# Two token pair buffers, a left ring of three, a new VectorE order in the second phase, weight group 1 in two parts, and last steps block by block

## The diff under test

The token pairs get two buffers (`x_blk` grows from two blocks to four, with a semaphore for each), and their gathers, cuts and transposes are issued at other places. The left ring of fc2 shrinks from four to three. In the second phase the items of VectorE and ScalarE stand in another order: ScalarE does the fc2 step's own two roundings ahead of the item, the four row additions of slab 0 are put in two pairs, and product slots are prepared in the order T1, T2, B21, T3. In group 0, VectorE's work is written out in an order of its own, `keep_warm(28)` becomes 2 and 12, weight group 1 is rounded and subtracted in two parts, and `p1(1)` comes later. The last three fc2 steps run block by block.

```diff
+    FIRST_ORDER = (B11, B21, T2, T3, T1, T4, B22)
+    NEXT_ORDER = (B11, T1, T2, B21, T3, T4, B22)
...
-        h_lo = sb("h_lo", [P, 4, SLAB], F32R)
+        h_hi = sb("h_hi", [P, 3, SLAB], F32R)
+        h_lo = sb("h_lo", [P, 3, SLAB], F32R)
         s2 = sb("s2", [P, SLAB])
         s3 = sb("s3", [P, SLAB])
-        x_blk = sb("x_blk", [P, 2, D])
+        x_blk = sb("x_blk", [P, 4, D])
         x_turned = sb("x_turned", [P, SB, Q, P])
         rows = sb("rows", [P, SB, D])
         b2_bc = sb("b2_bc", [P, D])
         x0_rows = h1[:, 0:2 * SB, :]
...
                 sp.dma_start(w2_raw[:, N % 3, :], w2_rows[row:row + P, :]).then_inc(w2_in[N % 3], 16)
 
             def cut_x(V):
-                sp.wait_ge(cut_out, 16 * (V + 1))
+                sp.wait_ge(cut_out[V % 2], 16 * (V // 2 + 1))
                 for bb in range(2):
-                    load_cut(sp, x_blk[:, bb, :], slots_dram[V % 2, bb], cut_in)
+                    load_cut(sp, x_blk[:, V % 2 * 2 + bb, :], slots_dram[V % 2, bb], cut_in[V % 2])
 
             load_w1(0)
...
             cut_x(0)
+            cut_x(1)
...
                 for g in range(GROUPS):
                     G, N = e * GROUPS + g, e * STEPS + 2 * g
-                    if not last and g == (2 if e else 3):
-                        cut_x(4 * e + 2)
+                    if e == 0 and g == 4:
+                        cut_x(2)
+                    if not last and g == (2 if e else 5):
+                        cut_x(4 * e + 3)
+                    if e < E - 2 and g == (5 if e else 7):
+                        cut_x(4 * e + 4)
...
                     if G + 3 < E * GROUPS:
                         load_w1(G + 3)
-                    if e == 0 and g == 0:
-                        cut_x(1)
-                    if not last and g == (4 if e else 5):
...
-                if V:
-                    pool.wait_ge(cut_T, 2 * V)
+                if V >= 2:
+                    pool.wait_ge(cut_T, 2 * (V - 1))
+                to = x_blk[:, V % 2 * 2:V % 2 * 2 + 2, :]
                 for bb in range(2):
                     at = (V + 4) * 2 + bb
                     pool.indirect_dma_start(
-                        x_blk[:, bb, :], None, x_rows,
+                        to[:, bb, :], None, x_rows,
                         bass.IndirectOffsetOnAxis(ap=gather_row[:, at:at + 1], axis=0)).then_inc(blk_in[bb], 16)
                 for bb in range(2):
                     pool.wait_ge(blk_in[bb], 16 * (V + 1))
-                pool.dma_start(slots_dram[V % 2].rearrange("b p d -> p b d"), x_blk[:, :, :]).then_inc(cut_out, 16)
+                pool.dma_start(slots_dram[V % 2].rearrange("b p d -> p b d"), to).then_inc(cut_out[V % 2], 16)
...
             pool.wait_ge(out_init, 16 * CHUNKS)
             gather_x(0)
             load_b2(0)
+            gather_x(1)
             pool.wait_ge(gates_stored, 16)
             gather_gates(0)
             gather_rows(0)
...
+            def w1_high_parts(part):
+
+                act.wait_ge(w1_T, 4)
+                if part == 0:
+                    act.activation(w1c_hi[:, 1, 0:3, :], w1t[:, 1:4, :], ACT.Copy).then_inc(w1a_hi_ready, 1)
+                else:
+                    act.wait_ge(w1_sums, 8)
+                    act.activation(w1c_hi[:, 1, 3:7, :], w1t[:, 4:8, :], ACT.Copy).then_inc(w1_hi_ready, 1)
...
             act.wait_ge(out_init, 16 * CHUNKS)
-            w1_high(1)
+            w1_high_parts(0)
             for u in range(4):
                 act.wait_ge(x_T, 2 * (u + 1))
                 first_term(xth[:, 4 * u, :], lambda i: yfull[:, i, u * UNIT:(u + 1) * UNIT])
+                if u == 0:
+                    w1_high_parts(1)
...
-                    act.wait_ge(p2_done, G + 1)
-                    if N >= 4:
-                        await_step(act, N - 4)
-                    act.activation(h_hi[:, N % 4, :], ps[:, BANK_C11, :], ACT.Relu).then_inc(h_hi_ready, 1)
                     if G == 0:
                         y_high(0, T4, 4, y21)
-                        y_high(0, B22, 0, y22)
-                    w2_high(N)
+                    act.wait_ge(p2_done, G + 1)
+                    if N >= 3:
+                        await_step(act, N - 3)
+                    act.activation(h_hi[:, N % 3, :], ps[:, BANK_C11, :], ACT.Relu).then_inc(h_hi_ready, 1)
+                    if G:
+                        w2_high(N)
                     act.wait_ge(p7_done, G + 1)
                     if G:
                         act.wait_ge(h_ready, N - (HT if g == 0 else 0))
                     act.activation(s3[:, :], running(G), ACT.Copy).then_inc(s3_ready, 1)
+                    if G == 0:
+                        y_high(0, B22, 0, y22)
+                        w2_high(N)
                     w2_high(N + 1)
...
+                            seed_eo(0, b)
                     act.wait_ge(p4_done, G + 1)
-                    if N >= 3:
-                        await_step(act, N - 3)
-                    act.activation(h_hi[:, (N + 1) % 4, :], running(G), ACT.Relu, bias=odd_bias).then_inc(h_hi_ready, 1)
+                    if N >= 2:
+                        await_step(act, N - 2)
+                    act.activation(h_hi[:, (N + 1) % 3, :], running(G), ACT.Relu, bias=odd_bias).then_inc(h_hi_ready, 1)
                     act.wait_ge(c22_done, G + 1)
                     act.activation(s3[:, :], running(G), ACT.Relu, bias=odd_bias).then_inc(c21_kept, 1)
...
@@ -569,28 +598,29 @@
                         seed_eo(2 * e + 1, 2)
                         act.wait_ge(c21_kept, GROUPS * (e + 1))
                         seed_eo(2 * e + 1, 3)
+                    await_step(act, N - 3)
+                    act.activation(h_hi[:, N % 3, :], h1[:, tile, :], ACT.Relu).then_inc(h_hi_ready, 1)
+                    w2_high(N)
...
                             seed_eo(2 * e + 2, b)
-                    await_step(act, N - 4)
-                    act.activation(h_hi[:, N % 4, :], h1[:, tile, :], ACT.Relu).then_inc(h_hi_ready, 1)
-                    w2_high(N)
 
         @block.vector
...
                 dve.tensor_tensor(w1c_lo[:, G % 2, :, :], w1t[:, 1:8, :], w1c_hi[:, G % 2, :, :].bitcast(F32),
                                   ALU.subtract).then_inc(w1_ready, 1)
 
+            def w1_low_parts(part):
+                if part == 0:
+                    dve.wait_ge(w1a_hi_ready, 1)
+                    dve.tensor_tensor(w1c_lo[:, 1, 0:3, :], w1t[:, 1:4, :], w1c_hi[:, 1, 0:3, :].bitcast(F32),
+                                      ALU.subtract).then_inc(w1a_ready, 1)
+                else:
+                    dve.wait_ge(w1_hi_ready, 2)
+                    dve.wait_ge(w1a_ready, 1)
...
                     dve.wait_ge(yt_done, 4 * e + 1)
                     dve.tensor_tensor(y12, y22, y12, ALU.subtract).then_inc(yt_done, 1)
                 if n == 3:
                     dve.wait_ge(yt_done, 4 * e + 2)
-                    dve.wait_ge(yc_ready, 7 * e + B21 + 1)
+                    dve.wait_ge(yc_ready, y_ready(e, B21))
                     dve.tensor_tensor(y21, y21, y11, ALU.subtract).then_inc(yt_done, 1)
 
...
                 dve.wait_ge(h_hi_ready, N + 1)
-                dve.scalar_tensor_tensor(h_lo[:, N % 4, :], full, 0.0, h_hi[:, N % 4, :].bitcast(F32), ALU.max, ALU.subtract
+                dve.scalar_tensor_tensor(h_lo[:, N % 3, :], full, 0.0, h_hi[:, N % 3, :].bitcast(F32), ALU.max, ALU.subtract
                                          ).then_inc(h_ready, 1)
...
@@ -846,7 +889,7 @@
             sum_w1(1, 0)
             sum_w1(1, 1)
             sum_w1(1, 2)
-            w1_low(1)
+            w1_low_parts(0)
             rotate_ps(0)
...
+            keep_c22(0, b1T[:, 1:2])
             y_low(0, B22, y22)
-            turn_x(0)
-            dve.wait_ge(b1_kept, 1)
+            w1_low_parts(1)
+            dve.wait_ge(p2_done, 1)
+            low_of(0, ps[:, BANK_C11, :])
+            keep_c12(0, b1T[:, 0:1])
+            w2_low(0)
+            w2_low(1)
+            low_of_c21(1)
...
+                        continue
                     bias = [b1T[:, e * HT + t:e * HT + t + 1] for t in (2 * g, 2 * g + 1)]
                     dve.wait_ge(p2_done, G + 1)
                     low_of(N, ps[:, BANK_C11, :])
...
+                    item = g if e else g - 2
                     if not last:
-                        if g == lag:
...
-                        if lag < g < 4 + lag:
-                            rotate(e + 1, 0, g - lag)
...
+                        if 1 <= item <= 3:
+                            rotate(e + 1, 0, item)
...
                             turn_x(4 * e + 3)
-                        if g > 5 + lag:
...
+                    keep_c22(G, bias[1])
+                    if G == 1:
+                        w1_low(G + 1)
...
                     w2_low(N + 1)
-                    if not last and g == 3 + lag:
+                    if not last and item == 3:
                         turn_x(4 * e + 2)
...
+                    if G == 1:
```

(133 more changed lines are left out.)

128 lines of the change are left out of this document (67 added, 61 removed).

## The program it belongs to

```python
x_right = hamilton(x_filtered, q_right_conj)
x_rotated = hamilton(q_left_n, x_right)
...
scores = jax.nn.softmax(xf @ gate_w.T, axis=-1)
topv, topi = jax.lax.top_k(scores, 2)
...
de = disp.reshape(E, cap, Dm)                                   # 8 x 1024 x 512
h = jax.nn.relu(jnp.einsum('ecd,ehd->ech', de, fc1_w) + fc1_b)  # 8 x 1024 x 2048
eo = jnp.einsum('ech,ehd->ecd', h, fc2_w) + fc2_b
out = x + jnp.sum(gathered * (gates * w)[:, :, None], axis=1)
```

## Baseline

| what | before |
|---|---|
| median of 3 runs, us | 1480.78 |
| the profiled execution's own time, us | 1480.76 |
| its span in the trace, us | 1479.0 |
| TensorE matmul busy, us (share of the span) | 1393.7 (94%) |
| VectorE busy, us | 1074.4 (73%) |
| ScalarE busy, us | 707.3 (48%) |
| TensorE busy in 110-150 us, us | 30.60 of 40.00 |
| TensorE busy in 240-290 us, us | 45.45 of 50.00 |
| TensorE busy in each 170 us from 320 to 1170 us, us | 166.99 to 167.38 |
| one round of fc2's weights to `w2_hi` (ScalarE, 128x512), mean ns | 623 |
| one subtraction to `w2_lo` (VectorE, 128x512), mean ns | 683 |
| one subtraction to `h_lo` from `h1` (VectorE, 128x512), mean ns | 685 |
| granted TensorE clock, mean over the span | 0.974 |

### Profiler output for the unedited kernel

One profiled execution on the slowest core, in us unless ns is written; L12 is line 12 of the kernel. 1 busy time (PEld: TensorE's weight loads), 2 busy tenths in 40 slices (PEclk: granted clock), 3 DMA queues, 4 the chain that ended last, 5 costly groups with the idle time before them and its releaser, 6 DMA issues. The chain is left out here.

```text
span 1479.0 us, 17990 instructions
## 1 busy us (share of the span) xinstructions
PE 1393.7 (94%) x6123; PEld 1128.6 (76%) x6123; DVE 1074.4 (73%) x1632; ACT 707.3 (48%) x1072; POOL 369.2 (25%) x322
## 2 busy tenths in 40 slices
PE   7557999999999999999999999999999999999996
PEld 5335887778878788778878788778877788788885
DVE  6886768777686768867687868867786868865553
ACT  5334445444464445544554545644555545544442
POOL 1062201550034210550034310542023400420021
PEclk9659999999999999999999999999999999999999
DMA  8464555575647564575646655575646744453232
GB/s 302 191 139 107 119 105 120 172 181 112 126 116 203 117 132 104 172 181 112 125 109 199 136 114 114 172 178 114 129 102 185 151 108 79 151 137 68 50 110 81
DMA packets 452141, 200.45 MB, mean 136 GB/s; under 512 B 398816, under 2 KB 401001, under 8 KB 450130
## 3 DMA queue, kind: packets, MB, share of 16 engines
q1 hardware_dynamic: 429922, 132.27, 40.1%
q0 software_dynamic: 22128, 67.03, 14.5%
HBM read 159.50 MB, written 39.98 MB: 135 GB/s over the span
## 5 line engine op out<-in xcount | busy, mean ns | idle before, releaser
L1041 PE MATMUL ps<-w_hi,h_hi 128*128 128x512 f32 x960 | 377.5, 393 | 14.6 <-DVE w_lo L754 14.5
L1042 PE MATMUL ps<-w_lo,h_hi 128*128 128x512 f32 x960 | 374.4, 390 | 0.0
L1018 PE MATMUL ps<-yc_hi,w1c_hi 128*128 128x512 f32 x896 | 352.2, 393 | 15.6 <-DVE h L889 8.7
L1019 PE MATMUL ps<-yc_lo,w1c_hi 128*128 128x512 f32 x896 | 350.2, 391 | 0.0
L1020 PE MATMUL ps<-yc_hi,w1c_lo 128*128 128x512 f32 x896 | 350.1, 391 | 0.0
L1046 PE MATMUL ps<-w_hi,h_lo 128*128 128x512 f32 x960 | 256.6, 389 | 0.0
L1041 PEld LDWEIGHTS ps<-w_hi,h_hi 128*128 128x128 f32 x960 | 180.6, 188 | 63.8 <-DVE w_lo L754 26.8
L1018 PEld LDWEIGHTS ps<-yc_hi,w1c_hi 128*128 128x128 f32 x896 | 169.1, 189 | 57.9 <-DVE h L889 8.3
L1046 PEld LDWEIGHTS ps<-w_hi,h_lo 128*128 128x128 f32 x960 | 180.2, 188 | 37.7
L1042 PEld LDWEIGHTS ps<-w_lo,h_hi 128*128 128x128 f32 x960 | 180.5, 188 | 36.9
L1020 PEld LDWEIGHTS ps<-yc_hi,w1c_lo 128*128 128x128 f32 x896 | 169.1, 189 | 35.6
(11 more groups left out here) (162 smaller groups left out, 1520.4 us busy)
## 6 DMA issues: line engine op xcount, KB each, us to landing
w_raw<-in_L_ffn_fc_w SPq DMA_DIRECT2D x256, 256.0 KB, 2.9
w_raw<-in_L_ffn_fc_w SPq DMA_DIRECT2D x512, 64.0 KB
slots_dram<-x_blk POOLq DMA_DIRECT2D x28, 512.0 KB, 3.3
x_blk<-slots_dram SPq DMA_DIRECT2D x224, 64.0 KB
out<-x_all SPq DMA_DIRECT2D x8, 1024.0 KB, 13.1
x_all<-in_x SPq DMA_DIRECT2D x7, 1024.0 KB, 13.7
b_bc<-in_L_ffn_fc_b POOLq DMA_DIRECT2D x8, 256.0 KB, 3.8
x_all<-in_x SPq DMA_DIRECT2D x4, 256.0 KB, 3.8
```

Of the source, the lines that this page charges most:

```text
L1018: pe.matmul(bank, hi, yc_hi[:, y, q, :], start=first and q == 0, stop=False, skip_group_check=True)
L1019: pe.matmul(bank, hi, yc_lo[:, y, q, :], start=False, stop=False, skip_group_check=True)
L1041: pe.matmul(eo_s[:, b, :], h_hi[:, c, blk], w2_hi[:, w, :], start=False, stop=False, skip_group_check=True)
L1042: pe.matmul(eo_s[:, b, :], h_hi[:, c, blk], w2_lo[:, w, :], start=False, stop=False, skip_group_check=True)
```

## Measured

New time over old: 0.9848, so faster.

After the change the kernel takes 1457.6 us (median of four runs, 1455.72 to 1459.35) against 1480.59 us (1479.81 to 1480.95): a ratio of 0.9848, 95% interval 0.9836 to 0.986, 23.0 us less. The profiled execution took 1457.3 us, with a span of 1455.5 us. TensorE's busy time went from 1393.7 to 1385.2 us and its share from 94% to 95%.

What follows compares the result with a forecast made beforehand. TensorE was taken to bound the kernel from about 112 us to its end, so only its idle time or useless matmuls could be won. Start 11.5, second phases 7 and end 2 were summed to 20 us: 1460.5 us, range 1452 to 1471.

Steps and rivals of the forecast that it cites:

- the start: First groups: fewer useless matmuls, shorter VectorE work and a second token buffer were to gain 11 to 12 us.
- the second phases: TensorE's 14.5 us of waiting for fc2's low weights: roundings first and halved row additions were to return 7 us.
- the end: After the last matmul: block-by-block additions and scatters save about 4 us, new idle time costs about 2; net 2 us.
- its slow side: Rings three deep and token cuts ahead of weight loads: 0.3 us at each of 112 fc2 steps, 34 us, giving 1501 us.
- the late transpose: VectorE stood 8.62 us at a transpose whose buffer was reloaded late; a second buffer removes it, 6.4 us for TensorE.
- the useless matmuls: Before the first group: 28 matmuls take 6.5 us and end after slot T2 is ready; halving them starts it earlier.
- VectorE's chain: Ahead of the first group: weight group 1's rounding and subtraction in parts get up to 2.9 us shorter.
- its doubt: At the start: the sum could fall short where the new start waits for the gathered tokens.
- the moved `p1(1)`: At the start: the moved p1 and the subtraction were to add 1 us, taken off the gain.
- the size of the tail: Last scatter starts 5.5 us after the last additions at 1465.69 us; with one addition and scatter left, about 4 us less.
- The new wait in front: Before the last steps: operands needed two steps earlier, roundings and subtraction making about 2 us of new idle time.
- The ring of three costs nothing: In the second phases: the left ring of three costs nothing, as the weights' ring of three already ties ScalarE.

## Looking back

### Why the prediction was right, and where its terms were off

The forecast was 1460.5 us with a range of 1452 to 1471; measured were 1457.6 us. TensorE sets the time from 112 us on, and what came back was its idle time. (Full pace means 43.52 us for the sixteen fc2 steps of a second phase, as the last expert runs them; a loss is what a second phase takes beyond that. Items are the pieces of the next expert's preparation; cuts are the DMAs that reload gathered tokens in blocks.) Of its three terms the start was sized well, the second phases too small, and the end had the wrong sign. (Their sum is 20.5 us and not the 20 that was written.) That the total came out within 3 us is in part luck: the second phases gave 4 us more than forecast and the end 4 us less, and the second phases' gain is what was left after about 10 us were given back in a way that the forecast had put on its slow side.

**The main cause of the measured outcome** is in two nearly equal halves. The start, up to the last fc2 step of expert 0's first slab, became 12.7 us shorter (245.48 to 232.74 us), of which the second pair buffer gives most: with the two buffers and the ring of three as the only changes the kernel took 1471.95 against 1479.3 us, because the transpose of the second token pair no longer waits 8.62 us for its reload with VectorE's list behind it. The second phases lost 12.4 instead of 23.5 us against full pace, 11.1 us less, since ScalarE no longer stands at the next expert's items, waiting for a sum of VectorE, while VectorE and then TensorE wait for ScalarE. In the second phases of experts 1 to 6 ScalarE stood so for 85 us in 24 places before, and not at all after. One such place in the kernel before, in the timelines of ScalarE, VectorE and TensorE:

```profile
433.31 1.06 ACT L467 ACTIVATE yc_hi<-yfull 128x1024 fp32r<-128x1024 f32 x1 [5.35 <-DVE yfull L768]
...
434.92 0.69 DVE L816 SCALAR_TENSOR_TENSOR h_lo<-h,h_hi 128x512 fp32r<-128x512 f32 x1 [1.69 <-ACT h_hi L592]
...
436.27 0.50 PE L1041 MATMUL ps<-w_hi,h_hi 128*128 128x512 f32 x1 [0.34 <-DVE w_lo L754]
```

A small rest, 1.65 us, came from the stretches between the second phases; its cause stays open.

**The start: 11 to 12 us forecast, 12.7 measured.** The forecast read the late transpose and the useless matmuls as the two causes, and both hold. The first product on T2, which stands behind the useless matmuls, began at 114.99 instead of 119.53 us, 4.5 us earlier where 5 were forecast. Restoring the 28 useless matmuls moved the end of that stretch back by 2.2 us. VectorE's chain gives 1.1 us (it begins at 87.81 instead of 88.94 us) and not the 2.9 that the split could have given: its first rotation then waited 1.27 us for the terms that ScalarE makes of the gathered tokens. The forecast had named the tokens as its doubt. The rest, about 1.2 us, is that `p1(1)` no longer stands ahead of the useless matmuls; the forecast had that move as a cost alone. The longest wait of TensorE, 6.4 us, was worth more than its length: the granted clock of 145 to 153 us was 0.57, and until 152 us the matmuls after the wait started 0.43 us apart instead of 0.227, about 1.8 us more. After the change the granted clock was 1.00 over 110 to 150 us. The forecast left that out, and had 1.0 for the moved `p1(1)`, whose six matmuls take 1.4 us.

**The second phases: 7 us forecast, 11.1 measured, and 20.8 possible.** The step that was mis-sized took half of the 14.5 us that TensorE is seen waiting for `w_lo`. Seen idle time is not the loss. A second phase of expert 1 took 46.39 us before against 43.52 at full pace, 2.87 us lost, while the trace shows waits of 0.23, 0.34 and 1.11 us in it, 1.68 in all: since the matmuls' ends are modelled and each overlaps the next one by 0.16 us, and the matmul after a wait takes 0.50 instead of 0.39 us, each stall costs some tenths more than it shows, and the smallest show nothing. The loss over all was 23.5 us, not 14.5.

What removes it was named only in part. The forecast gave it to ScalarE's roundings ahead of its items and the halved additions. The runs show that VectorE's new places and ScalarE's new place largely stand in for each other: with neither (the kernel before with two buffers and the ring of three) the loss is 23.6 us; with ScalarE's roundings first and VectorE's old order it is 4.6 (one transpose and one rotation stay where the change put them); with the new VectorE order, ScalarE's items first and the cuts moved, as told below, it is 8.7; with both and the cuts moved it is 2.7. In the kernel with 8.7 us of loss ScalarE still stands 51 us in 18 places at its items; so a good part of that standing costs TensorE little once VectorE's items lie elsewhere. What the transpose and the rotation, which no run put back, give by themselves was not isolated. Roundings first as the only change to the old kernel took 1524.8 us, since there one scatter of GpSimd in each of seven experts lasted 19.4 to 20.1 us and ScalarE waited 57.8 us in all for the bias load behind it; which of the change's other parts keeps it from this was not isolated.

**What the change gave back, and the forecast missed:** about 10 of the 23.5 us. Eight cuts of a token pair of the expert after next stand at tile 8 of the second phase in the queue of the weight loads, just when the rows of slab 1 are gathered. Moving them to tile 12, and nothing else, brought 1445.52 us, 12.1 us less than after, and the second phases to a loss of 2.7 us, 9.7 us less. The forecast had this mechanism, cuts ahead of weight loads, as its way to the slow side, with 0.3 us at each of 112 steps. It exists, but in a few waits: TensorE's longest, 2.88 us in expert 1, comes from it. There the clock fell too (0.79 granted over 438 to 446 us, matmuls 0.43 us apart), so that this one second phase lost 4.6 us.

**The end: 2 us gained by forecast, 2.0 us lost in the profiled run.** The step that failed is the size of the tail. The forecast took 4 us off 5.5, but those 5.5 us began with an addition at 1465.69 us, 1.5 us before the last matmul started (1467.19), and so ran beside matmuls. From the last matmul to the last scatter it was 4.01 us, became 1.97, and so 2.0 us shorter. The new wait in front was sized rightly (about 2 us, measured 2.25). What was left out is the clock: in 1434 to 1440 us it was granted at 0.72, the matmuls started 0.43 us apart, and about 1.6 us were lost. With the fall the last stretch, from the last expert's slab 0 on, is 59.4 us, in profiled executions without it 57.8, and with the old end 57.4: the new end costs 0.4 or 2.0 us and gains nothing.

**The ring of three costs nothing** held: with it and the two buffers the kernel of before has the same second phases, 46.40 to 46.45 us for experts 1 to 6.

### What to carry to other kernels

Size a gain from landmarks, the same instruction in two places with known work between, against a stretch that runs at full pace; a sum of visible waits was 14.5 us here where 23.5 were lost. When an order of work is changed, look at the queues that the moved items share: a reload placed ahead of weight loads cost 10 us that one line gave back. An order that is right in one kernel can be wrong in another: ScalarE's roundings first are worth 6 us here, with the cuts moved, and made the older kernel 44 us slower, where GpSimd's scatters then lasted 19.4 us.

### What the runs showed of the hardware

GpSimd's indirect scatter, in most places about 1 us of its time, took 19.39 us while VectorE ran instructions with two inputs from SBUF back to back. It ended within the first instruction of another kind, a transpose. The timeline of VectorE in the kernel of before with ScalarE's roundings put ahead of its items as the only change:

```profile
449.70 0.68 DVE L754 TENSOR_TENSOR w_lo<-w_raw,w_hi 128x512 fp32r<-128x512 f32 x1
450.30 1.21 DVE L775 TENSOR_TENSOR yfull<-yfull 128x1024 f32<-128x1024 f32 x1
451.44 1.29 DVE L790 STREAM_TRANSPOSE x_turned<-x_blk 128x512 f32<-128x512 f32 x2
```

The scatter that began at 433.00 ended at 452.39 us. In the kernel before, a scatter of the same kind, of expert 6, took 7.21 us from 1265.81 us, until VectorE stood idle from 1272.13 to 1273.82. But the two scatters behind the long one, from 452.70 and 454.47 us, took 1.47 and 1.50 us while VectorE again ran such instructions back to back, so these alone do not make a scatter long. GpSimd's spans are rough, but the bias load that follows is late by the same measure. The Trainium skill, page "SBUF — State Buffer", section "Who interferes with whom", says that a VectorE instruction with two SBUF inputs contends with a GpSimd instruction that reads SBUF, as its second input comes through a shared read interface; the scatter reads its row numbers from SBUF, and the long scatter of this trace agrees, the two behind it do not. The same section of the Trainium skill reports that `tensor_tensor` did not stall a DMA in its probe. The Trainium skill, page "SBUF — State Buffer", section "Summary: rules for kernel authors", says that the second one to issue blocks until the first finishes; here the long scatter lasted through some 20 instructions of VectorE, and the measurement decides. That the port is the cause was argued from the times, not isolated by a run.

The clock after a short idle time was not the same in each run: after 2.25 us of idle it was granted at 0.72 in one profiled execution (1434 to 1440 us), and after 2.24 us at 1.00 in another (1424 to 1430 us, the kernel with the cuts at tile 12), with the same work before and behind. Of six profiled executions with that idle time, 2.24 to 2.29 us, the clock fell in two.
